# Attention: the value products of a head in two visits of four key chunks instead of four visits of two

## The edit

Chunks 0 to 3 of the head before are now multiplied in one visit in unit 2, and chunks 4 to 7 in one in unit 6; before, two chunks each went to units 1, 3, 5 and 7. The loads of the next values move with them.

```diff
-        VALUES_AT = ((), (0, 1), (), (2, 3), (), (4, 5), (), (6, 7))
+        VALUES_AT = ((), (), (0, 1, 2, 3), (), (), (), (4, 5, 6, 7), ())
@@
-                    if not first and (h, r) in ((2, 2), (2, 4), (2, 6), (3, 0)):
-                        load_values(g, (2, 4, 6, 0).index(r) if h == 2 else 3)
+                    if not first and (h, r) in ((2, 3), (2, 4), (2, 7), (3, 0)):
+                        load_values(g, (3, 4, 7, 0).index(r))
```

## What the kernel has to compute

```python
scores = jnp.einsum('bhqd,bhkd->bhqk', q / math.sqrt(HEAD_DIM), k)
scores = scores + attention_bias
scores = jnp.where(src_mask, -jnp.inf, scores.astype(jnp.float32))
probs = jax.nn.softmax(scores, axis=-1).astype(v.dtype)
ctx = jnp.einsum('bhqk,bhkd->bhqd', probs, v)
```

## Where the time went without the edit

| | |
|---|---|
| median of 3 runs | 2520.57 us (2516.33 to 2523.42) |
| profiled execution | 2524.43 us, its span 2522.7 us |
| attention's value products, first and last start | 583.5 and 1631.9 us |
| busy in the span: PE, DVE, ACT, POOL | 2330.3, 1675.5, 1296.6, 1191.6 us |
| DVE normalization (L1146), 61 of them in 600:1600 | 425 ns each |
| ACT spreading of the reciprocals (L1076), one seen | 0.40 us |

### Profiler output for the unedited kernel

How to read it: one execution, slowest core, us unless ns; L and a number is a source line. 1 busy time by engine, 2 the same in 40 slices (tenths; PEclk the granted TensorE clock), 3 DMA queues, 4 the chain that set the end, 5 groups by cost and what they waited for, 6 DMA issues and landing times. The chain is left out here.

```text
span 2522.7 us, 45817 instructions
## 1 busy us (share of the span) xinstructions
PE 2330.3 (92%) x14700; PEld 1700.0 (67%) x14764; DVE 1675.5 (66%) x2928; ACT 1296.6 (51%) x2304; POOL 1191.6 (47%) x720
## 2 busy tenths in 40 slices
PE   7359989978999999999999999869999999999999
PEld 2137667656666666666666666557787877878787
DVE  7846656637889989898898989745444444444443
ACT  4314333337888888888888888732211112121121
POOL 3432332319988988889988989311000010000100
PEclk9669999989999999999999999979999999999999
DMA  5138888889999999999999999352201111011100
GB/s 192 48 122 289 301 277 281 300 322 396 338 335 343 352 330 338 336 365 332 328 336 371 330 332 328 128 149 88 79 30 58 62 46 54 29 58 62 46 34 17
DMA packets 243554, 540.11 MB, mean 214 GB/s; under 512 B 30113, under 2 KB 83361, under 8 KB 243489
## 3 DMA queue, kind: packets, MB, share of 16 engines
q1 hardware_dynamic: 234274, 526.74, 59.1%
q10 hardware_dynamic: 9216, 12.59, 1.5%
HBM read 421.76 MB, written 117.47 MB: 214 GB/s over the span
## 5 line engine op out<-in xcount | busy, mean ns | idle before, releaser
L963 POOL TENSOR_TENSOR b_bias<-b_bias,b_mask 128x1024 f32<-128x1024 f32 x448 | 946.7, 2155 | 148.9 <-DMA b_mask<-mask_scratch 75.0
L1060 ACT ACTIVATE b_prob<-b_bias,b_negmax 128x1024 f32<-128x1024 f32 x512 | 588.3, 1149 | 99.8 <-DVE b_negmax L1122 96.7
L1122 DVE CUSTOM_DVE_ANT_0 b_bias<-b_p_s,b_bias 128x1024 f32<-128x1024 f32 x512 | 620.2, 1211 | 28.5 <-POOL b_bias L963 17.7
L1131 DVE COPY b_probt<-b_p_tb 128x512 f32<-128x512 f32 x512 | 352.8, 689 | 100.8 <-PE b_p_tb L999 100.8
L1470 ACT ACTIVATE f_act_f<-f_p_h,f_b 128x512 f32<-128x512 f32 x128 | 87.3, 687 | 582.2 <-PE f_p_h L1383 582.2
L981 PE MATMUL b_p_s<-b_key,b_q 128*128 128x512 f32 x1024 | 366.6, 439 | 19.1 <-DMA b_q<-q_scratch 13.4
L1331 POOL TENSOR_TENSOR f_yb<-f_y,f_b 128x512 f32<-128x512 f32 x32 | 41.2, 1286 | 719.8 <-DVE f_y L1498 713.8
L999 PEld LDWEIGHTS b_p_ta<-k_ident,b_prob 128*128 128x128 f32 x2048 | 235.5, 141 | 132.5 <-issue 87.3
L999 PE MATMUL b_p_ta<-k_ident,b_prob 128*128 128x128 f32 x2048 | 314.9, 276 | 8.9 <-ACT b_probt L1069 4.0
L999 PE MATMUL b_p_tb<-k_ident,b_prob 128*128 128x128 f32 x2048 | 323.0, 280 | 0.0
L1069 ACT ACTIVATE b_probt<-b_p_ta 128x512 f32<-128x512 f32 x512 | 299.4, 585 | 17.3 <-PE b_p_ta L999 7.9
(11 more groups left out here) (192 smaller groups left out, 3105.2 us busy)
## 6 DMA issues: line engine op xcount, KB each, us to landing
b_bias<-in_fside_Bx16xSxS SPq DMA_DIRECT2D x512, 512.0 KB, 5.7
b_key<-k_scratch SPq DMA_DIRECT2D x64, 512.0 KB, 5.9
b_q<-q_scratch SPq DMA_DIRECT2D x64, 512.0 KB, 6.7
q_scratch<-a_out_hi SPq DMA_DIRECT2D x64, 256.0 KB, 2.4
q_scratch<-a_out_lo SPq DMA_DIRECT2D x64, 256.0 KB, 2.5
k_scratch<-a_out_hi SPq DMA_DIRECT2D x64, 256.0 KB, 3.8
k_scratch<-a_out_lo SPq DMA_DIRECT2D x64, 256.0 KB, 3.8
c_xin<-in_x SPq DMA_DIRECT2D x4, 2048.0 KB, 11.0
```

The source lines that it names most:

```text
L963: pool.tensor_tensor(bias[:, buf, :], bias[:, buf, :], mask[:, r, :], ALU.add).then_inc(masked, 1)
L1060: act.activation(prob[:, j % NPROB, :], bias[:, j % NBIAS, :], ACT.Exp, bias=negmax[:, h % 2, col:col + 1], scale=-1.0, accum_out=total[:, ...
L1122: dve.tensor_tensor_reduce(bias[:, j % NBIAS, :], p_s[j % 2][:, :], bias[:, j % NBIAS, :], -1.0, NO_KEY, ALU.add, ALU.min, negmax[:, h % 2 ...
L1131: dve.tensor_copy(probt[:, h % 2, r // 2, NKC // 2:NKC, t * P:(t + 1) * P], p_tb[j % 2][:, :].rearrange("p (c n) -> p c n", n=P)).then_inc ...
```

## Forecast, written ahead of the run

TensorE bounds the attention before; after, a loop of waits through double visits does: 8.69 + 9.11 = 17.8, less 0.1, 17.7 us per head against 16.49. 1.2 us times 63 heads is 76 us slower: 2597 us, 8 in 10 between 2550 and 2622.

## Measured

New time over old: 1.0246, so slower.

The changed kernel takes 2580.83 us (median of 4, 2576.7 to 2586.63) against 2518.79 us (median of 4): ratio 1.0246, 95% interval 1.022 to 1.0272, slower by 62 us. The profiled execution took 2576.7 us, its span is 2575.0 us, 52.3 us over that of the profiled execution before.

A forecast was written before the change was run, and what follows sets the result against it.

The forecast's parts named there:

- The bound ahead of the change is TensorE's queue: Attention, 600 to 1600 us: TensorE bounds it, busy 198 us of every 200, VectorE and ScalarE about 180 and 176.
- The join saves TensorE 0.38 us for each visit that goes: Value products on TensorE: two of four visits per head go, saving 0.75 us per head if TensorE stays fed.
- A chain from VectorE's copy to the next visit closes a loop of 8.61 us: Attention, four units: waits from VectorE's second-half copy through a whole double visit to the next such copy take 8.61 us.
- three score tiles: Attention buffers: only three score tiles, one first-half bank and in-order engines bridge the products between a unit's transpose halves.
- the spreading of the reciprocals adds 0.08: ScalarE, after the visit in unit 2: spreading the reciprocals adds about 0.08 us to the loop.
- the normalization adds about 0.5: After the visit in unit 6: the normalization comes between and adds about 0.5 us to the loop.
- 0.1 us off: Per head: 0.1 us subtracted, since the 1.30 us from first-half copy to value products may hold some TensorE queueing.
- The sum: Whole kernel: 17.7 us per head, 1.2 us more, times 63 heads 76 us slower; slower had chance 0.82.
- the prediction's 16.49: Attention before the change: a head takes 997.8 us / 60.5 = 16.49 us.
- The other side: Attention: unseen slack keeps TensorE full, 47 us gained, 2473 us; faster by over 0.3% had chance 0.13.

## Looking back

### Why the prediction was right, and which of its terms were off

The main cause: in the changed kernel all 32 products of a double visit lie in a closed loop of waits, and a turn of the loop takes longer than TensorE's work for the same four units. The loop goes from the double visit to TensorE's transposes of the second half, to VectorE's copy of them, to VectorE's next two score minima (a copy of a second half stands between them), to ScalarE's exponential, to the first-half copy that comes next in ScalarE's list and frees the one bank `p_ta`, and by TensorE's first-half transposes to the next double visit. A turn measured 8.59 us after the visit in unit 2 and 8.96 us after the one in unit 6, 17.55 us for a head, where TensorE's full queue had made 16.5. With the double visits moved ahead of the first-half transposes, all else left as it was, the kernel took 2524.17 us against 2520.83 before the change and 2580.83 with it: 57 of the 62 us came back, with the products as long as ever and the loads of the values where the change had put them. With the visits behind the second-half transposes instead it took 2582.9 us: VectorE's copy was no longer held up, and nothing came back.

- *The bound ahead of the change is TensorE's queue.* Right. It was busy 198 of 200 us, and 0.4 us more of ScalarE twice in each head moved the kernel before by 2 us, to 2523.15.
- *The join saves TensorE 0.38 us for each visit that goes, 47 us in all, if it stays fed.* Only partly shown. 16 more products took 0.87 us (1.87 from products to next transposes, against 1.00 before), against an estimate of 0.85, so a join does save. The 47 us never showed in a time: with the visits ahead of the transposes TensorE was busy 193 instead of 198 of 200 us in a kernel as long as the one before, 16.04 instead of 16.39 us per head, which is 0.35 less and not 0.75.
- *A chain from VectorE's copy to the next visit closes a loop of 8.61 us.* Right in size, 8.59, but the path through it was wrong at one link. With j for the unit of the visit, the exponential of j+5 was put behind ScalarE's exponential of j+4 and first-half copy (0.60). In the trace it starts 1.26 us after the start of its own score minimum, 1118.79 to 1120.05, which is the distance found wherever VectorE sets the start, and ScalarE would have been free 0.1 us sooner. Two ways of nearly equal length run there: ScalarE's exponential and copy (2.90 us), and VectorE's minimum, copy, minimum (3.00), and the second decides. That the size agrees is in part luck: 0.60 is the duration of the copy, ScalarE alone needs 0.50 from start to start, and VectorE's way happened to make it 0.60. For the same reason 0.41 us more on ScalarE in that place, 0.29 of its own time, lengthened the turn by only 0.19; the changed kernel with that addition took 2596.6 us. (The prediction also speaks of three score tiles. There are two; it is the scores that run three units ahead. No term hangs on it.)
- *After the visit in unit 2 the spreading of the reciprocals adds 0.08.* It added nothing: the spreading began 0.49 us after the copy ahead of it, and the exponential 0.47 after the spreading and 1.26 after its minimum, as without it.
- *After the visit in unit 6 the normalization adds about 0.5.* It added 0.37 (8.96 against 8.59). On VectorE the next minimum starts 0.96 us after the copy ahead of it (1126.78 to 1127.74) instead of 0.60, and since VectorE's way decides, that is all of it; ScalarE's copy of the reciprocals delays an exponential by 0.16 there, but the next one waits 0.21 for the minimum anyway.
- *0.1 us off, since TensorE's own queueing may be in the 1.30 us from first-half copy to products.* There was next to none: with TensorE idle and waiting the same stretch took 1.27 us. This deduction was right in sign for another reason, the two items above.
- *The sum.* 1.2 us per head was forecast. One head of the trace, 17.55, gives 1.06 over the prediction's 16.49, but 16.49 was itself a little low: averaged over 56 heads it is 17.53 us against 16.54, 0.99 more, and times 63 that is 62 us, the measured loss; the value products show 61.4 from first to last. 76 us was forecast and 62 measured, 2597 and 2580.83 us. Per head, the forecast had 0.08 and 0.13 us too much after the two visits and 0.05 too little in the head before, against the 0.1 taken off.
- *The other side, slack in the loop and TensorE full at 2473 us.* It did not come: TensorE waited 172 times in 1000 us for ScalarE's first-half copy, once before.

The Trainium skill, "Perfetto Trace Analysis", section "Identifying the Most-Contended Engine", says to optimize the engine with the highest occupancy first, and to judge TensorE's headroom by the useful work of its matmuls and by the busy share of its weight loads, not by matmul busy time. In the kernel before, matmuls were busy 198 of 200 us and weight loads 136. Judged by matmul busy time alone this change looks good, since it is meant to spare the fullest engine; the measured time went the other way. The same page's "Optimization Strategy" fits what the trace shows: it says to look for gaps on that engine and for the semaphore behind them, and that "Consistent bubbles" can mean too few buffers. Here three gaps, of 0.56, 0.21 and 0.41 us in one head of the trace, recur in each head and end with the copy out of the one bank for the first half. That another bank there would close them was not tried; the kernel's tiles for scores, halves and products already take eight banks of 512 numbers in each partition.

What stays open: which wait holds the kernel with the visits moved ahead 3 us over the kernel before (its heads take 16.60 us on average, 0.05 more, which times 63 is the 3 us), and the 4 of the 16 us of the ScalarE addition that 0.19 per head does not tell, which are less than the spread of either kernel's runs.

### What to carry to other kernels

When engines work in turns over a few buffers, write down the loop (whose start waits for whose end, through which buffer) and sum it from start to start; a block of work placed on it must be compared with the slack of the loop, not only with the time that it saves on the busiest engine. Fewer and larger blocks keep the work but put more of it into one turn: here 0.87 us more in a turn made 8.59 and 8.96 us where TensorE needs about 8.3, so the slack was some 0.5 us in one turn and 0.2 in the other, and the loss 62 us. Where a block has no reader nearby, try it where its engine waits anyway: one place earlier in the same unit gave back 57 us, one place later nothing. And where two ways of nearly equal length meet in a loop, sum both: what is added to the shorter one costs only what exceeds the difference.

### What was not expected of the hardware

A short ScalarE instruction between two others took less of the engine's time than its duration: one of 0.41 us lengthened the distance from the start of a first-half copy to that of the next exponential, where ScalarE waits for nobody, from 0.50 to 0.79 us, by 0.29, as ends and starts overlap (it began 0.48 us after a copy of 0.58, and the next began 0.31 after it). Of these 0.29 us the loop felt 0.19 where VectorE's way had been 0.1 us longer than ScalarE's, and nothing where the normalization had made it 0.3 us longer.
